# Two attention layers on eight cores: maximum tiles two steps ahead, ring rows copied on chip, five stage buffers, sums added on VectorE

**Profiler page.** How to read it: one execution, slowest core, us unless ns; L and a number is a source line. 1 busy time by engine, 2 the same in 40 slices (tenths; PEclk the granted TensorE clock), 3 DMA queues, 4 the chain that set the end, 5 groups by cost and what they waited for, 6 DMA issues and landing times.

```text
span 860.5 us, 9984 instructions; the slowest of 8 cores (845.3 to 860.5 us)
## 1 busy us (share of the span) xinstructions
PE 771.7 (90%) x3898; PEld 528.1 (61%) x3898; DVE 493.2 (57%) x469; ACT 277.6 (32%) x331; POOL 234.0 (27%) x151
## 2 busy tenths in 40 slices
PE   2899998998888888997987999999999988989888
PEld 1688888995444444443543488678899843444346
DVE  4766512155765766676664964864131574766493
ACT  1522512303333334333433620524122132334350
POOL 0222011302342444333334430231031043243340
PEclk9999999999998999999999999999999999999999
DMA  8298698739768496886866732178873769589651
GB/s 223 61 267 236 182 295 258 182 99 257 166 134 258 89 253 146 224 170 135 257 130 148 185 129 74 60 194 215 276 232 99 184 215 259 136 234 236 191 104 73
DMA packets 70046, 156.24 MB, mean 182 GB/s; under 512 B 11344, under 2 KB 34000, under 8 KB 68048
## 3 DMA queue, kind: packets, MB, share of 16 engines
q1 hardware_dynamic: 60272, 146.39, 59.8%
q10 hardware_dynamic: 6848, 4.35, 6.0%
q0 software_dynamic: 2880, 4.87, 2.1%
HBM read 116.48 MB, written 35.13 MB: 176 GB/s over the span
## 4 chain that ended last, share of the span: by engine, by line
PE 47%; DMA 19%; DVE 12%; ACTq 7%; issue 6%; ACT 5%; SPq 3%; POOL 1%; POOLq 0%; DVEq 0%
DMA R<-r_scratch 9%; PE ps L600 9%; PE ps L602 9%; PE ps L601 9%; PE ps L665 6%; PE ps L633 4%; DMA R<-rowf 4%; ACTq L363 4%; PE ps L652 3%; PE ps L655 3%; DVE accs L1092 3%; ACTq L942 3%; DVE nmax L1073 2%; ACT R_float L912 2%; SPq L413 2%
## 5 line engine op out<-in xcount | busy, mean ns | idle before, releaser
L1073 DVE TENSOR_REDUCE nmax<-ps 128x1 f32<-128x1024 f32 x144 | 175.1, 1216 | 133.0 <-PE ps L633 132.7
L600 PE MATMUL ps<-R 128*128 128x512 f32 (+1 forms) x648 | 223.2, 344 | 8.1 <-DVE R L1191 4.0
L602 PE MATMUL ps<-R 128*128 128x512 f32 (+1 forms) x648 | 222.2, 343 | 0.0
L601 PE MATMUL ps<-R 128*128 128x512 f32 (+1 forms) x648 | 222.1, 343 | 0.0
L912 ACT ACTIVATE R_float<-ps 128x1024 f32<-128x1024 f32 x144 | 141.9, 1023 | 229.1 <-PE ps L655 191.3
L665 PE MATMUL ps<-R_float,images 128*64 128x512 f32 x576 | 144.7, 626 | 0.0
L600 PEld LDWEIGHTS ps<-R 128*128 128x128 f32 x648 | 123.3, 190 | 29.7 <-issue 6.8
L601 PEld LDWEIGHTS ps<-R 128*128 128x128 f32 x648 | 123.2, 190 | 14.9
L602 PEld LDWEIGHTS ps<-R 128*128 128x128 f32 x648 | 123.3, 190 | 14.2
L633 PE MATMUL ps<-Kmax,R 128*128 128x512 f32 x288 | 100.1, 429 | 25.6 <-DVE nmax L1073 22.5
L652 PE MATMUL ps<-R 128*128 128x512 f32 x288 | 95.4, 413 | 30.9 <-DMA R<-r_scratch 13.8
(11 more groups left out here) (63 smaller groups left out, 562.5 us busy)
## 6 DMA issues: line engine op xcount, KB each, us to landing
R<-q_scratch SPq DMA_DIRECT2D x18, 1024.0 KB, 9.2
wraw<-in_wqkv SPq DMA_DIRECT2D x18, 768.0 KB, 8.0
R<-r_scratch SPq DMA_DIRECT2D x54, 256.0 KB, 8.8
k_scratch<-R SPq DMA_DIRECT2D x12, 1024.0 KB, 6.6
R<-k_scratch SPq DMA_DIRECT2D x24, 512.0 KB, 11.4
R<-q_scratch SPq DMA_DIRECT2D x18, 512.0 KB, 9.8
q_scratch<-R SPq DMA_DIRECT2D x12, 512.0 KB, 7.9
r_scratch<-R SPq DMA_DIRECT2D x24, 256.0 KB, 4.3
```

The source lines that it names most:

```text
L600: pe.matmul(out, a[0], b[0], start=first, stop=False)
L601: pe.matmul(out, a[0], b[1], start=False, stop=False)
L602: return pe.matmul(out, a[1], b[0], start=False, stop=last)
L1073: dve.tensor_reduce(nmax[:, n % 2, j:j + 1], D(1) if spare and j % 2 else D(2), AX_X, ALU.max, negate=True).then_inc(max_taken, 1)
```

**Old kernel.**

| what | value |
|---|---|
| time, 3 runs | 862.96 us median, 862.17 to 867.16 |
| the profiled execution | 862.33 us; span 860.5 us on core 4, cores 845.3 to 860.5 |
| busy: PE / DVE / ACT / POOL | 90% / 57% / 32% / 27% |
| DMA | 156.24 MB, mean 182 GB/s |
| one maximum's reduction (L1073) | 1216 ns, x144 |
| one exponential (L912), 128x1024 | 1023 ns, x144 |
| one odd addition (L1092) | 1435 ns, x36; median piece about 1.23 us |
| one even addition on POOL (L1317) | 2505 ns, x36 |

**Task.**

```python
qkv = x @ Wqkv                                  # x: 4 x 1024 tokens x 768, after the group norm
rel_h = einsum('bhwc,hkc->bhwk', r_q, Rh)       # row bias: 32 values per query and head
rel_w = einsum('bhwc,wkc->bhwk', r_q, Rw)       # column bias
bias = rel_h[..., :, None] + rel_w[..., None, :]
scores = scale * einsum('bqc,bkc->bqk', q, k) + bias
attn = softmax(scores, axis=-1)
out = einsum('bqk,bkc->bqc', attn, v)
return out @ Wproj + bproj
```

**Modification.**

`LATE` goes from 3 to 1, so 14 instead of 12 maximum tiles stand in the value stage before the passes. Of the query channels only the last of four ring tiles is loaded (256 KB); ScalarE copies the other three on chip, and bias rows and the row of maxima follow the copies. In ScalarE's step the exponential comes ahead of the row's issue. Two of the four spreads of the reciprocals are issued by Pool, and reciprocals, spreads and normalisation stand at steps 2, 3, 7 instead of 0, 1, 6. VectorE adds both accumulators in each pass (in the last of a layer it did so before), so TensorE sums one of them. Pool's first even sum stands ahead of the second bias load in layer 0. Five stage pairs instead of two use the tiles of the first queries and keys, whose loads move behind all stores. The late key tile of layer 1 (`load_km(5)`) is loaded ahead of the first pass's transfers.

```diff
-LATE = 3
+LATE = 1
+STAGES = 5
-RECIPS_AT, SPREAD_AT, NORMALISE_AT = 0, 1, 6
+COPIES_AT = [{7: (0, 1), 1: (2,)}, {7: (0, 1), 0: (2,)}]
+RECIPS_AT, SPREAD_AT, NORMALISE_AT = 2, 3, 7
+SPREADS_BY_ACT = (0, 1)
+SPREADS_BY_POOL = (2, 3)
...
 def added_before(l, n):
-    return 3 * (PASSES[0] * l + n) + l
+    return 4 * (PASSES[0] * l + n)
+def copies_before(l, n):
+    return (SET - 1) * ((PASSES[0] - 2) * l + n - 2)
...
-        stage = [[rtile(24 + 2 * i + low) for low in range(2)] for i in range(2)]
+        stage = [[rtile(first + low) for low in range(2)] for first in (24, 26, 18, 20, 22)]
...
 # load_row: when a ring row of maxima may be written
-                engine.wait_ge(sc_done, steps_before(l, n - 1))
+                engine.wait_ge(ring_copied, copies_before(l, n + 1))
...
 # load_set_part(l, n, i)
-                if i == 0:
+                if n > 1:
+                    sp.wait_ge(ring_copied, copies_before(l, n) + (2, 3)[i])
+                elif i == 0:
                     rows = high_queries(l, n).rearrange("r (v s) -> r v s", v=1)
                     sp.dma_start(dst[CHANNELS], rows.to_broadcast([HD, SET, S])).then_inc(set_loaded[e][0], 16)
...
+            def load_channels(l, n):
+                dst = ring.bitcast(F32)[CHANNELS, SET * (n % 2) + SET - 1, :]
+                sp.dma_start(dst, high_queries(l, n)).then_inc(channels_loaded, 16)
...
                     sp.wait_ge(sc_done, steps_before(l, n))
+                    load_channels(l, n + 1)
+                    load_q2(l, n + 1)
                     for i in range(2):
                         load_set_part(l, n + 1, i)
-                    load_q2(l, n + 1)
...
 # SyncE, loads of the first pass: moved from the middle of the stores to behind the last one
-                load_score_codes(0)
-                for i in range(2):
-                    sp.wait_ge(stage_stored[i], stored_after(l, STAGED.index(("r", 0)) - 1 + i))
-                load_qm(l, 0)
-                load_keys(0)
-                load_q2(l, 0)
...
+                for i in range(STAGES):
+                    sp.wait_ge(stage_stored[i], stored_after(l, last_of_stage(i)))
+                load_qm(l, 0)
                 for c, chunk in ((0, 7), (1, 8), (2, 8)):
                     sp.wait_ge(ws_ready, CHUNKS * l + chunk + 1)
                     load_max_codes(c)
                     load_km(c)
+                load_q2(l, 0)
+                load_score_codes(0)
+                load_keys(0)
...
 # sums (TensorE), in all passes but the last
-                    pe.wait_ge(added, added_before(l, n + 1))
-                    pe.wait_ge(added_even, 3 * (PASSES[0] * l + n + 1))
-                    for part, first in ((acc, True), (acc_even, False)):
-                        for i in range(4):
-                            done = pe.matmul(ps[i * HW:(i + 1) * HW, 7, 0:QUARTER], ones[:, 0:HW],
-                                             part[:, i * QUARTER:(i + 1) * QUARTER], start=first, stop=not first,
-                                             tile_position=(0, i * HW))
+                    for i in range(4):
+                        done = pe.matmul(ps[i * HW:(i + 1) * HW, 7, 0:QUARTER], ones[:, 0:HW],
+                                         acc[:, i * QUARTER:(i + 1) * QUARTER], start=True, stop=True, tile_position=(0, i * HW))
...
 # ScalarE
+            def copy_channels(l, n, i):
+                first = SET * (n % 2)
+                if i == 0:
+                    act.wait_ge(channels_loaded, 16 * ((PASSES[0] - 2) * l + n - 1))
+                copy(ring[:, first + i, :], ring[:, first + SET - 1, :].bitcast(F32)).then_inc(ring_copied, 1)
...
+                if ahead < PASSES[l]:
+                    exps(l, ahead, v)
+                of = n + (1 if u < SET else 2)
+                if 1 < of < PASSES[l]:
+                    for i in COPIES_AT[l].get(u, ()):
+                        copy_channels(l, of, i)
                 if u == LATE and n + 1 < PASSES[l]:
                     row_out(l, n + 1)
                     load_row(act, l, n + 1, ROWS_BY_ACT, row_loaded_by_act)
-                if ahead < PASSES[l]:
-                    exps(l, ahead, v)
...
 # VectorE
+            def add_accumulators(l, n):
+                dve.wait_ge(added, added_before(l, n) + 3)
+                dve.wait_ge(added_even, 3 * (PASSES[0] * l + n + 1))
+                dve.tensor_tensor(acc, acc, acc_even, ALU.add).then_inc(added, 1)
...
+                if u == STEPS - AHEAD:
+                    add_accumulators(l, n)
```

More of the change, by code:

```diff
@@ L63 @@
 FIRST_MAX = {(3, 4): (0, 0), (3, 5): (0, 1), (4, 0): (0, 2), (5, 0): (0, 3), (4, 1): (0, 4), (5, 1): (0, 5), (4, 2): (0, 6),
-             (5, 2): (0, 7), (5, 3): (1, 0), (4, 4): (1, 1), (4, 5): (1, 2), (5, 4): (1, 3)}
+             (5, 2): (0, 7), (4, 3): (1, 0), (5, 3): (1, 1), (4, 4): (1, 2), (4, 5): (1, 3), (5, 4): (1, 4), (5, 5): (1, 5)}
 V_ORDER = [(d, k) for d in range(4) for k in range(CT)] + [(d, k) for k in range(4) for d in (4, 5)] + [
@@ L120, in stored_after, with last_of_stage @@
     return 16 * sum(STORES[what] for layer in range(l + 1) for i, (what, _) in enumerate(STAGED)
-                    if i % 2 == z % 2 and (layer < l or i <= z))
+                    if i % STAGES == z % STAGES and (layer < l or i <= z))
+def last_of_stage(i):
+    return max(z for z in range(NSTAGED) if z % STAGES == i)
 def w_slot(j):
@@ L274, in two_layers @@
         lo_staged = sem("lo_staged")
-        stage_stored = [sem("stage_stored0"), sem("stage_stored1")]
+        stage_stored = [sem("stage_stored%d" % i) for i in range(STAGES)]
         rel_done = sem("rel_done")
@@ L290, in two_layers @@
         bias_loaded = [[sem("bias_loaded%d%d" % (e, i)) for i in range(2)] for e in range(2)]
+        channels_loaded = sem("channels_loaded")
+        ring_copied = sem("ring_copied")
         row_loaded = [sem("row_loaded0"), sem("row_loaded1")]
@@ L305, in two_layers @@
         recips_ready = sem("recips_ready")
-        recip_loaded = sem("recip_loaded")
+        recip_loaded_by_act = sem("recip_loaded_by_act")
+        recip_loaded_by_pool = sem("recip_loaded_by_pool")
         last_recip = sem("last_recip")
@@ L320, in stage_at @@
             z = STAGED.index((what, m))
-            return z, [stage[z % 2][i] for i in PART[what]]
+            return z, [stage[z % STAGES][i] for i in PART[what]]
         def stage_free(engine, l, z):
-            after(engine, stage_stored[z % 2], stored_after(l, z - 2) if z > 1 else stored_after(l - 1, NSTAGED - 2 + z) if l else 0)
+            i = z % STAGES
+            if z >= STAGES:
+                engine.wait_ge(stage_stored[i], stored_after(l, z - STAGES))
+            elif l > 0:
+                engine.wait_ge(stage_stored[i], stored_after(l - 1, last_of_stage(i)))
         def bias_bank(r):
@@ L363, in load_row, with spread_recips, wait_for_recips @@
                 engine.dma_start(to[:, :, rows], rowf[rows, :].bitcast(F32)).then_inc(loaded[e], 16)
+        def spread_recips(engine, l, n, quarters, loaded):
+            engine.wait_ge(recips_ready, recips_before(l, n) + 1)
+            after(engine, an_ready, PASSES[0] * l + n)
+            for i in quarters:
+                e, half = i // 2, i % 2
+                rows = recip_quarters[i * HW:i * HW + 1, :].rearrange("o (r s) -> o r s", r=1)
+                engine.dma_start(recip[own[e], half * QUARTER:(half + 1) * QUARTER],
+                                 rows.to_broadcast([1, HD, QUARTER])).then_inc(loaded, 16)
+        def wait_for_recips(engine, count):
+            engine.wait_ge(recip_loaded_by_act, 16 * len(SPREADS_BY_ACT) * count)
+            engine.wait_ge(recip_loaded_by_pool, 16 * len(SPREADS_BY_POOL) * count)
         def place_of(l, n):
@@ L399, in store_split @@
                 sp.wait_ge(lo_staged, NSTAGED * l + z + 1)
-                tiles = rtile(24 + 2 * (z % 2), 2).bitcast(F32).rearrange("p (l s) -> p l s", l=2)
-                done = stage_stored[z % 2]
+                tiles = rtile((24, 26, 18, 20, 22)[z % STAGES], 2).bitcast(F32).rearrange("p (l s) -> p l s", l=2)
+                done = stage_stored[z % STAGES]
                 if what == "k":
@@ L532, in _ @@
                     load_km(c)
-                for i in range(2):
-                    sp.wait_ge(stage_stored[i], stored_after(l, NSTAGED - 2 + i))
+                load_q2(l, 0)
+                load_score_codes(0)
+                load_keys(0)
                 sp.wait_ge(v_done, (CT - 1) * l + 4)
@@ L563, in _ @@
                     load_km(3)
+                else:
+                    sp.wait_ge(max_done, steps_before(l, 1) + STEPS // 2)
+                    load_km(5)
                 for n in range(PASSES[l] - 1):
                     during_pass(l, n)
-                    if n == 0 and l > 0:
-                        sp.wait_ge(max_done, steps_before(l, 1) + STEPS // 2)
-                        load_km(5)
                 sp.wait_ge(max_done, steps_before(l, PASSES[l]))
```

(39 more changed lines are left out.)

**Effect.** The kernel now needs 7.3% less time.

| | before | after |
|---|---|---|
| median | 862.57 us (861.55 to 867.16, 4 runs) | 800.93 us (799.54 to 819.04, 4 runs) |
| ratio to before | | 0.927, 95% interval 0.9225 to 0.9316 |
| span by core | 845.3 to 860.5 us | 789.1 to 800.1 us |
| DMA | 156.24 MB | 145.22 MB |

In the run at 819 us the cores of one die had a lower granted clock (0.96) and a longer span, as happened in single runs of nearly every kernel here, and comparisons leave such runs out.

The account below looks back on a forecast made before the run. The prediction took TensorE to bound the passes, busy 215.36 of 246 us; -42 us removed, +10 for maxima, +12 for resurfacing waits, -2 for stage buffers and +5 for late loads gave -17 us: 846 us, range 831 to 858.

Parts of the forecast that it names:

- the waits for maxima: In the passes, TensorE's 22.5 us of waits for VectorE's maxima were to grow by 10 us.
- the other waits: Waits of TensorE taken away in the passes were to resurface in part as others, 12 us.
- The list of waits: TensorE's waits for bias rows, exponentials, the maximum row and a late key tile were to go, 33.9 us.
- The sums: On TensorE, 16 passes were to need half of the 1.07 us of row sums, saving 8.5 us.
- Transfers: TensorE's 13.8 us of waits for bias rows were to go, with 256 KB left of the 1 MB query broadcast.
- The lead: The row of maxima leaves two steps earlier in a pass, removing TensorE's 4.5 us of waits for it.
- The late loads and the stage buffers: First queries' and keys' loads behind the last store cost 5 us; five stage buffers save 2 us in projections.
- The rival: Late loads delay maxima and scores some 12 us per layer, copies delay exponentials: 867 us; no separate chance given.

**Why the prediction was wrong, and where it was right.**

**The main cause.** ScalarE issued transfers in front of exponentials that TensorE, VectorE and Pool were waiting for. In the kernel before these were four spreads of the reciprocals (2.5 and 3.5 us in two passes) and two transfers of the row of maxima (1.8 to 2.8 us) in each pass. The change puts the exponential ahead of the row, moves the spreads away from it and gives two of the four to Pool, while the maxima run two steps further ahead. The kernel before, given only this lead, this order of ScalarE and the moved spreads, took 819.0 us (ratio 0.9504), 43 of the 62 us. The exponential put first alone was worth 25 us there. In the changed kernel, with four spreads by ScalarE at step 1 again, now right behind the row, it took 862.6 us, and with four by ScalarE at step 3 it took 817.4 us. The Trainium skill, page "Trainium Kernel Development and Optimization", section Key Constraints, says of transfers issued from several engines that this only saves the sequencer's issue time. The runs agree, and show what this time can be worth: sharing four small transfers between two issuing engines gave 19 us.

**The step that failed: the waits for maxima.** The prediction held that VectorE already made TensorE wait 22.5 us for maxima, that one more addition per pass would let this grow by another 10, and that 12 us of the other waits would come back in new places. The waits for maxima fell to 6.5 us, with VectorE busy for 17.7 us in a pass of 20.7; of new waits the trace shows 4.7 us for keys, 1.0 us for an evacuation by ScalarE and 4.0 us with no releaser named. The waits for maxima did not come from VectorE's load. They were the end of a chain that began at ScalarE's issues: late exponential, late addition, late maximum. With only the row put ahead of the exponential again in the changed kernel, and VectorE's work untouched, they were 19.9 us and 27 us of the gain were gone (ratio 0.9585 instead of 0.9271); with the four spreads back behind the row they were 35.2 us. "x <- nmax" named the last link.

**What was not priced at all.** The spreads' move was in the diff and left out of the sum, and the row's issue entered it only by the listed waits for exponentials. The kernel before had ScalarE's issues of spreads and row on its chain of waits, with 2.9% and 3.7% of the span, 57 us together; in the changed kernel their share is below 0.5%, and the passes gained 52.6 us. The line was there to be read: the profile's page shows no busy time for issuing, so ScalarE looked 68% idle.

**The list of waits was not the whole price.** The prediction added up TensorE's listed waits, 33.9 us without those for maxima. On core 4, layer 0's passes lost 24.4 us of TensorE's idle time (288 less 252.45, against 253 less 241.90) and 10.6 us of its busy time:

```profile
200.00:488.00 288.00, 252.45 (x1113) 129.48 (x1114) 193.33 (x155) 111.26 (x135) 111.42 (x82) 0.97 0.74 178
```

```profile
193.00:446.00 253.00, 241.90 (x1020) 122.64 (x1019) 201.50 (x165) 137.20 (x166) 119.35 (x104) 0.99 0.67 166
```

(the first row is before, the second after; columns: stretch, its us, busy us of TensorE, its weight loads, VectorE, ScalarE, GpSimd; granted clock, DMA share, GB/s). The idle time is what the list holds: in these windows the waits for maxima fell from 15.0 to 2.9 us and those for bias rows, exponentials and the row from 22.0 to 5.9. The busy time is not in the list. About 5 us of it are the halved sums of 11 passes. The rest goes with the clock: with only the lead added to the kernel before, so with all its sums, the same passes took TensorE 245.1 busy us at 1.00 instead of 252.45 at 0.97. TensorE still idled for 24.9 of 270 us in that kernel, so what raised the clock is not simply that idle time went away, and it stays open.

**The sums.** Half of the row sums was priced at 8.5 us. A set takes 0.64 us instead of 1.07, so 16 passes save 6.9 us. The mechanism was right and the size a little high.

**Transfers.** The prediction expected the waits for bias rows, 13.8 us, to end with the 1 MB broadcast. They fell to 4.4 us; with the broadcast put back alone they were 20.8 us, and some 10 us of the gain were gone (about 0.938 instead of 0.927). Right in mechanism, and the size a little high. But they also hang on when a pass needs its rows: with the broadcast in place and only the lead added to the kernel before they were 0.4 us.

**The lead.** The prediction counted it with 4.5 us, the waits for the row. Added alone to the kernel before it gave more, some 19 us (842.9 and 844.2 us against 861.0 to 865.4). Added to the exponential's move it gave nothing (ratio 0.9806 with both, 0.9706 with the exponential alone), since it moved the row's issue into the step of the spreads. Put back to 3 in the changed kernel it cost some 51 us (about 0.987), with 30.0 us of waits for the row. So its worth depends on where spreads and row stand, and no single figure holds for it.

**The late loads and the stage buffers.** The prediction charged 5 us for the first queries and keys, now loaded behind the last store, and gave the five stage buffers 2 us. No wait for them stood ahead of the first scores, which came 7.3 us earlier on core 4 and 5.5 us on core 0; layer 1's projections with the output gained 3.1 us more. The charge was wrong in sign. Single executions scatter here: in six kernels with five stage pairs the first scores came at 191.8 to 196.9 us on these two cores, in five kernels with two pairs at 194.4 to 200.5 us. With the lead put back to 3 they still came at 191.9 and 196.9 us, so the lead is not what gained. That the buffers are is likely, as TensorE's waits of 3.8 us for the last weight splits are gone too, but no run took them apart from ScalarE's earlier split of a weight chunk, which the change has in the same stage.

**The rival.** Late loads and copies that delay exponentials were to bring 867 us. The copies take 3 us per pass on ScalarE, and fit into gaps behind its exponentials: TensorE waited 1.3 us for exponentials in the whole span.

**What to carry to other kernels.**

Issuing a transfer took ScalarE 0.5 to 2.8 us here (median 0.6), its next exponential started only behind it, and a page of busy times does not show it: before pricing a change, list what each compute engine issues, in which step, and what stands right behind it. Put issues behind the result that others wait for, avoid two groups in one step, and give some to an engine with time. When waits name the last link of a chain, follow the chain back to what started it before adding the waits up. And test parts together: here three of them cost 27, 51 and 62 us when taken out of the changed kernel; put into the kernel before, the exponential's order gave 25 us, the lead some 19, both together 17, and all three 43.

**What the runs showed of the hardware.**

- The later issues of one block took longer. In the changed kernel with the four spreads back at step 1, this is the chain of waits in one pass (start us, us, what), two issues of the row and then four spreads:

```profile
308.64 0.56 ACTq L384
...
309.23 0.60 ACTq L384
...
309.93 0.56 ACTq L393
...
310.51 0.60 ACTq L393
...
311.14 0.73 ACTq L393
...
311.91 2.30 ACTq L393
```

  Six issues take 5.6 us, the last alone 2.3. Two issues took 1.2 to 1.3 us in the changed kernel. What the last one waits for is not shown.
- An addition of VectorE that ran beside two of Pool's took 2.61 us, and Pool's two took 5.69; alone VectorE's took 1.22 us. The Trainium skill, page "SBUF — State Buffer", section "SBUF: two separate sides", states that a VectorE operation with two SBUF inputs and a Pool operation that reads SBUF lock each other out for a whole instruction. The trace agrees: Pool's first ran from 315.44 us, and at its 2.41 us (median) ended at 317.85, VectorE's, begun at 316.31, ended 1.07 us after that at 318.92, and Pool's second, of 2.4 us when alone, took 3.28. So an exponential that came late also made the additions that follow it collide.
- TensorE's granted clock fell after such a stall: the window behind it shows 0.65, between two at 1.00 (2.4 GHz), so a part of it ran at 1.2 GHz (columns as above):

```profile
308.31:320.00 11.69, 7.95 (x32) 4.29 (x30) 7.49 (x6) 4.12 (x5) 6.28 (x6) 1.00 0.87 250
320.00:324.90 4.90, 4.70 (x13) 1.72 (x14) 2.41 (x3) 0.00 (x0) 1.13 (x1) 0.65 0.42 160
324.90:334.50 9.60, 9.60 (x47) 4.99 (x45) 8.08 (x8) 7.33 (x9) 2.48 (x2) 1.00 0.21 55
```

  TensorE had been busy 7.95 of 11.69 us before it. Eight value matmuls took 3.16 us there and 1.94 at full clock.
